# An attention loop in half steps, with score groups issued as pairs and no matmuls on a tile of ones

### What is the reference?

```python
for i in range(0, S, w2):                 # 8 windows of up to 64 tokens, 32 apart
    start, end = max(0, i - w4), min(S, i + window_size - w4)
    qw, kw, vw = q[:, start:end] * scale, k[:, start:end], v[:, start:end]
    attn = jax.nn.softmax(jnp.einsum('bqd,bkd->bqk', qw, kw), axis=-1)
    wo = jnp.einsum('bqk,bkd->bqd', attn, vw)
    # neighbouring windows overlap by half and are blended with a linear ramp
out = ctx @ wproj + bproj + residual      # 16 heads of 8 channels
```

### Which lines change?

- Two score groups, one of the upper and one of the lower partitions, are issued as one pair whose matmuls alternate between the two. A pair fills two banks; one maximum and one exponential of 1,024 elements a partition read them. Each kind of score has one such pair of banks, where it had two banks used in turn.
- The loop is written in half steps with the same order of work: transpose of the maxima, a pair of each kind, the products with the values, and again a pair of each kind. Transposed sums, context and projection of a sequence come later, partly in the next step.
- The calls of `keep_busy` in the loop go (2, 2 and 5 matmuls a step); of those ahead of the loop, 10 become 8.
- The bf16 parts and the turned maxima get two buffers; their semaphores are kept apart by buffer. The turned maxima always use the bank `pst`.
- The order of work on the other engines follows.

```diff
-        parts = sb("parts", [P, 3, 2, LINE], BF16)
         nm = sb("nm", [P, 8, H2])
         mp = sb("mp", [P, 2, 2, 2, H2], BF16)
-        mt = sb("mt", [4 * H2, S], BF16)
-        prob = [sb(f"prob{i}", [P, H2, 2, WIN]) for i in range(2)]
+        mt = [sb(f"mt{i}", [4 * H2, S], BF16) for i in range(2)]
+        prob = sb("prob", [P, 2, H2, 2, WIN])
         pvs = sb("pvs", [P, 4, P])
...
+            parts_of = [attention.enter_context(nc.sbuf_tensor(f"parts{i}", [P, 3, 2, LINE], BF16)) for i in range(2)]
...
-        bk = [ctx.enter_context(nc.psum_tensor(f"bank{i}", [P, 512], F32)) for i in range(8)]
-        psa, psb, (psv, pst), (w0b, w1b) = bk[0:2], bk[2:4], bk[4:6], bk[6:8]
+        psa, psb = [ctx.enter_context(nc.psum_tensor(f"pair{i}", [P, 2, 512], F32)) for i in range(2)]
+        bk = [pair[:, i, :] for pair in (psa, psb) for i in range(2)]
+        bk += [ctx.enter_context(nc.psum_tensor(f"bank{i}", [P, 512], F32)) for i in range(4, 8)]
+        (psv, pst), (w0b, w1b) = bk[4:6], bk[6:8]
...
             write_parts(1)
+            read_stacks(1)
             write_mrow(0, 0)
-            read_stacks(1)
+            write_parts(2)
...
             def step(b):
                 write_mrow(b, 1)
-                if b == 0:
-                    write_parts(2)
-                elif b + 2 < B:
+                if b + 2 < B:
                     read_stacks(b + 2)
                 if b + 1 < B:
                     write_mrow(b + 1, 0)
-                if b == 0:
-                    read_stacks(2)
                 if b + 3 < B:
                     write_parts(b + 3)
                 if b == B - 2:
...
-            def spans(g):
...
+            def spans(eo, sel):
+
+                return [(half, 32 * (4 * sel + 2 * half + eo)) for half in range(2)]
+
+            def scores_a(b, pair):
+
+                if pair == 0:
+                    pe.wait_ge(stack_ready[b % DEEP], after(stack_ready[b % DEEP], 96 * (b // DEEP + 1)))
+                pe.wait_ge(max_done, after(max_done, 4 * b + pair))
+                eo, sel, n = pair // 2, pair % 2, b % DEEP
                 for h2 in range(H2):
-                    for half, at in halves:
...
+                    for half, at in spans(eo, sel):
+                        for par in range(2):
+                            rows_ = slice(64 * par, 64 * par + ROWS)
+                            m = pe.matmul(psa[WIN * half:WIN * half + WIN, par, WIN * h2:WIN * h2 + WIN],
+                                          qst[n][eo][rows_, h2, at:at + WIN], kst[n][rows_, h2, at:at + WIN],
+                                          start=True, stop=True)
+                            if h2 == H2 - 1 and half == 1:
+                                m.then_inc(a_done, 1)
+
+            def scores_b(b, pair):
+
+                eo, sel, n = pair // 2, pair % 2, b % DEEP
+                if sel == 0:
+                    pe.wait_ge(mrow_ready[eo], after(mrow_ready[eo], 64 * (b + 1)))
+                pe.wait_ge(exp_done, after(exp_done, 4 * b + pair))
                 for h2 in range(H2):
-                    for half, at in halves:
-                        m = pe.matmul(bank[WIN * half:WIN * half + WIN, WIN * h2:WIN * h2 + WIN],
-                                      kst[n][rows_, h2, at:at + WIN], qst[n][eo][rows_, h2, at:at + WIN],
-                                      start=True, stop=True)
-                m.then_inc(b_done, 1)
-
-            def transpose_m(b, hf, bank):
+                    for half, at in spans(eo, sel):
+                        for par in range(2):
+                            rows_ = slice(64 * par, 64 * par + MROWS)
+                            m = pe.matmul(psb[WIN * half:WIN * half + WIN, par, WIN * h2:WIN * h2 + WIN],
+                                          kst[n][rows_, h2, at:at + WIN], qst[n][eo][rows_, h2, at:at + WIN],
+                                          start=True, stop=True)
+                            if h2 == H2 - 1 and half == 1:
+                                m.then_inc(b_done, 1)
+
+            def transpose_m(b, hf):
+
                 pe.wait_ge(mp_step, after(mp_step, 4 * b + 2 * hf + 2))
+                pe.wait_ge(norm_step, after(norm_step, 3 * (2 * b + hf - 2)))
                 for sel in range(2):
-                    m = pe.transpose(bank[0:32, 64 * sel:64 * sel + 64].bitcast(BF16),
+                    m = pe.transpose(pst[0:32, 64 * sel:64 * sel + 64].bitcast(BF16),
                                      mp[:, sel].rearrange("p c a h -> p (c a h)"), idb[:])
                 m.then_inc(mt_done, 1)
 
...
             def turn_sums(b, eo):
 
                 pe.wait_ge(pvs_ready, after(pvs_ready, 2 * b + eo + 1))
-                pe.wait_ge(norm_step, after(norm_step, 3 * (2 * b + eo)))
+                pe.wait_ge(mt_ready, after(mt_ready, min(2 * b + eo + 3, 2 * B)))
...
+            def half_step(b, eo):
+
+                ahead, prep, later = b + 1 < B, b + 3 < B, b + 4 < B
+                if eo == 0:
+                    transpose_m(b, 1)
+                elif ahead:
+                    transpose_m(b + 1, 0)
+                scores_b(b, 2 * eo)
+                if ahead:
+                    scores_a(b + 1, 2 * eo)
+                if eo == 0:
+                    if prep:
+                        pe.wait_ge(att_ready, after(att_ready, b - 1))
+                        project_qk(b + 3)
+                    if not ahead:
+                        turn_tokens(0)
+                    if b:
+                        turn_sums(b - 1, 1)
+                else:
                     if ahead:
-                        scores_a(b + 1, g)
...
+                        if prep:
+                            pe.wait_ge(qk_ready, after(qk_ready, 4 * (b + 4)))
+                        project_v(b + 1, 0)
+                        project_v(b + 1, 1)
+                    if b:
+                        project_out(b - 1)
+                    if not ahead:
+                        turn_tokens(1)
+                    turn_sums(b, 0)
+                probs_v(b, 2 * eo)
+                scores_b(b, 2 * eo + 1)
+                if ahead:
+                    scores_a(b + 1, 2 * eo + 1)
+                if eo == 0:
+                    if b:
+                        if prep:
+                            pe.wait_ge(qk_ready, after(qk_ready, 4 * (b + 4)))
+                        gather_context(b - 1)
+                elif later:
                     pe.wait_ge(v_ready, after(v_ready, 4 * (b + 2)))
-                    transpose_x(b + 3)
...
+                    transpose_x(b + 4)
+                elif not ahead:
                     turn_tokens(2)
-                probs_v(b, 3)
...
+                probs_v(b, 2 * eo + 1)
 
             for b in range(B):
-                step(b)
+                for eo in range(2):
+                    half_step(b, eo)
+            pe.wait_ge(late_loaded, after(late_loaded, 128))
+            first(0, 0)
+            turn_sums(B - 1, 1)
+            first(0, 1)
+            pe.wait_ge(att_ready, after(att_ready, B - 1))
+            gather_context(B - 1)
+            first(0, 2)
+            project_out(B - 1)
...
-            def exp(b, g):
-                act.wait_ge(b_done, after(b_done, 8 * b + g + 1))
-
-                act.wait_ge(pv_done, after(pv_done, 4 * b + g // 2 - 1))
-                act.activation(prob[g // 2 % 2][:, :, g % 2, :], psb[g % 2][:].rearrange("p (h q) -> p h q", h=H2),
+            def exp(b, pair):
+                act.wait_ge(b_done, after(b_done, 8 * b + 2 * pair + 2))
+
+                act.wait_ge(pv_done, after(pv_done, 4 * b + pair - 1))
+                act.activation(prob[:, :, :, pair % 2, :], psb[:].rearrange("p a (h q) -> p a h q", h=H2),
                                ACT.Exp).then_inc(exp_done, 1)
+
+            def copy_ctxt(b):
+                act.wait_ge(ctx_done, after(ctx_done, b + 1))
+                act.wait_ge(proj_done, after(proj_done, b))
+                act.activation(ctxt[:], w1b[:, PAD:PAD + S], ACT.Identity, bias=col[:, BV:BV + 1]
+                               ).then_inc(ctxt_ready, 1)
 
...
-            def maxima(b, g):
-                dve.wait_ge(a_done, after(a_done, 8 * b + g + 1))
-                dve.wait_ge(mp_step, after(mp_step, 4 * (b - 1) + 2 * (g // 4) + 2))
-                dve.tensor_reduce(nm[:, g, :], psa[g % 2][:].rearrange("p (h k) -> p h k", h=H2), AX_X, ALU.max,
+            def maxima(b, pair):
+
+                dve.wait_ge(a_done, after(a_done, 8 * b + 2 * pair + 2))
+                eo, sel = pair // 2, pair % 2
+                dve.wait_ge(mp_step, after(mp_step, 4 * (b - 1) + 2 * eo + 2))
+                groups = nm[:, 4 * eo:4 * eo + 4, :].rearrange("p (a s) h -> p a s h", a=2)[:, :, sel, :]
+                dve.tensor_reduce(groups, psa[:].rearrange("p a (h k) -> p a h k", h=H2), AX_X, ALU.max,
                                   negate=True).then_inc(max_done, 1)
 
             def copy_mt(b, hf):
```

(238 more changed lines are left out.)

48 lines of the change are left out of this document (11 added, 37 removed).

### What does the profiler show before the change?

One profiled execution on the slowest core, in us unless ns is written; L12 is line 12 of the kernel. 1 busy time (PEld: TensorE's weight loads), 2 busy tenths in 40 slices (PEclk: granted clock), 3 DMA queues, 4 the chain that ended last, 5 costly groups with the idle time before them and its releaser, 6 DMA issues.

```text
span 338.9 us, 10357 instructions
## 1 busy us (share of the span) xinstructions
PE 284.3 (84%) x4168; PEld 223.3 (66%) x4168; DVE 224.2 (66%) x634; ACT 141.1 (42%) x282; POOL 75.3 (22%) x116
## 2 busy tenths in 40 slices
PE   4865479599897988969998899887899989999992
PEld 2323356387775766747876787565697779778992
DVE  7554764466758376452645626498857898798986
ACT  1343136328354462734226235654536216624220
POOL 5453240311403141000101010215540024003020
PEclk9775558859789796995558557999989999999999
DMA  6107752377617365271710340000000000101011
GB/s 183 43 0 202 167 120 47 106 164 174 172 35 177 92 122 150 52 186 35 142 22 6 120 143 3 0 2 0 0 2 1 0 2 0 32 2 31 2 32 32
DMA packets 21902, 23.71 MB, mean 70 GB/s; under 512 B 3296, under 2 KB 18528, under 8 KB 21856
## 3 DMA queue, kind: packets, MB, share of 16 engines
q1 hardware_dynamic: 21856, 23.06, 27.2%
HBM read 14.67 MB, written 8.13 MB: 67 GB/s over the span
## 4 chain that ended last, share of the span: by engine, by line
PE 47%; DVE 17%; issue 9%; SPq 8%; DMA 8%; ACT 7%; POOL 2%; ACTq 0%; DVEq 0%; POOLq 0%
PE bank L655 6%; SPq L285 5%; PE bank L407 5%; PE bank L450 4%; DMA qst<-mt 4%; PE bank L371 4%; PE bank L430 3%; PE bank L392 3%; DVE xh L1032 3%; PE bank L440 3%; PE bank L637 3%; PE bank L639 3%; PE bank L638 3%; DVE acc L1371 2%; DMA vmsk<-in_vmask 2%
## 5 line engine op out<-in xcount | busy, mean ns | idle before, releaser
L1073 DVE TENSOR_REDUCE nm<-bank 128x8 f32<-128x512 f32 x64 | 43.6, 688 | 28.3 <-PE bank L392 28.2
L878 POOL TENSOR_TENSOR rs<-ve,mhalf 128x2 f32<-128x2 f32 (+1 forms) x24 | 19.4, 810 | 137.4 <-DVE ve L1029 130.6
L740 ACT ACTIVATE prob<-bank 128x512 f32<-128x512 f32 x64 | 36.6, 600 | 29.1 <-PE bank L407 28.6
L392 PE MATMUL bank<-kst,qst 48*64 48x64 bf16 x1024 | 32.5, 213 | 6.4 <-issue 4.3
L830 ACT ACTIVATE sg<-bank 128x512 f32<-128x512 f32 x32 | 18.9, 601 | 43.5 <-PE bank L639 42.0
L655 PEld LDWEIGHTS bank<-wds,hh 128*128 128x128 f32 x256 | 32.3, 191 | 7.0 <-issue 5.4
L655 PE MATMUL bank<-wds,hh 128*128 128x128 f32 x256 | 33.7, 277 | 2.8 <-DVE acc L1371 2.3
L392 PEld LDWEIGHTS bank<-kst,qst 48*64 48x64 bf16 x1024 | 25.4, 125 | 16.0 <-issue 13.3
L407 PE MATMUL bank<-qst,kst 50*64 50x64 bf16 x1024 | 31.0, 213 | 3.9 <-DMA qst<-mt 3.5
L430 PE MATMUL bank<-prob,vb 128*32 128x64 f32 x1024 | 27.8, 258 | 7.6 <-issue 4.7
L1371 DVE SCALAR_TENSOR_TENSOR acc<-bank,rt,acc 128x128 f32<-128x128 f32 x112 | 32.6, 341 | 1.2
(11 more groups left out here) (140 smaller groups left out, 498.8 us busy)
## 6 DMA issues: line engine op xcount, KB each, us to landing
qst<-stack_scratch SPq DMA_DIRECT2D x32, 216.0 KB, 4.8
stack_scratch<-parts SPq DMA_DIRECT2D x16, 216.0 KB, 2.5
kst<-stack_scratch SPq DMA_DIRECT2D x16, 216.0 KB, 5.0
stack_scratch<-parts SPq DMA_DIRECT2D x16, 144.0 KB, 2.4
stack_scratch<-parts SPq DMA_DIRECT2D x16, 72.0 KB, 2.1
qst<-mt SPq DMA_DIRECT2D x64, 4.0 KB
out_x<-fin SPq DMA_DIRECT2D x4, 256.0 KB, 2.3
xs<-in_x SPq DMA_DIRECT2D x1, 896.0 KB, 7.2
```

What stands on the lines that cost most here:

```text
L392: m = pe.matmul(psa[g % 2][WIN * half:WIN * half + WIN, WIN * h2:WIN * h2 + WIN], qst[n][eo][rows_, h2, at:at + WIN], kst[n][rows_, h2, at ...
L740: act.activation(prob[g // 2 % 2][:, :, g % 2, :], psb[g % 2][:].rearrange("p (h q) -> p h q", h=H2), ACT.Exp).then_inc(exp_done, 1)
L1073: dve.tensor_reduce(nm[:, g, :], psa[g % 2][:].rearrange("p (h k) -> p h k", h=H2), AX_X, ALU.max, negate=True).then_inc(max_done, 1)
```

### How fast was the old version?

| | |
|---|---|
| median of 3 runs | 341.01 us (338.57 to 344.02) |
| profiled execution | 340.69 us, span 338.9 us |
| TensorE matmul busy | 284.3 us, 84% of the span |
| VectorE, ScalarE, GpSimd busy | 224.2, 141.1, 75.3 us |
| mean granted TensorE clock | 0.832 of full speed |
| chain that ended last | PE 47%, DVE 17%, issue 9%, SPq 8%, DMA 8%, ACT 7% |

### What was predicted before the run?

TensorE was taken to bound the loop: about 16.7 us a step at full clock and 19.2 at half clock, 18 us half and half, eight times 1.8 or 14.5 us less. Predicted 326 us, range 309 to 347.

### Faster or slower?

The edit saved 9.2% of the run time.

| | before | after |
|---|---|---|
| median | 342.44 us (338.57 to 344.02, 4 runs) | 308.23 us (307.51 to 310.41, 4 runs) |
| profiled execution | 340.69 us, span 338.9 | 307.6 us, span 305.8 |
| TensorE matmul busy | 284.3 us (84%) | 238.8 us (78%) |
| mean granted clock | 0.832 | 0.893 |

The ratio is 0.908, with a 95% interval of 0.898 to 0.918. It compares fast executions alone, those within 1.5% of the fastest of their kernel, and comes to about 31 us; the medians differ by 34 us, the two profiled spans by 33 us.

What follows compares the result with a forecast made beforehand.

Steps and rivals of the forecast that it cites:

- TensorE bounds the loop: In the eight attention steps: TensorE works 15.99 of 19.5 us at nearly full clock, 21.96 of 22.3 at half clock.
- the store's wait: Store of the row of maxima: half a step (8 to 9 us) until use, so most of its wait should vanish.
- The transfer of 3.41 us: Store of the row of maxima: observed 3.41 us of transfer plus four issues ahead of it.
- Alternating rows: Score matmuls issued as pairs: nothing gained at the fast clock, up to 3 us a step at the slow one.
- 16.0 - 1.8: Full-clock step: 16.0 us of TensorE work less 1.8 for removed matmuls on ones; 2.5 given back makes about 16.7.
- The matmuls on ones: Nine matmuls a step on the tile of ones, removed from the loop: about 1.8 us a step saved.
- What is given back: Single-buffered bank pairs and the cut of the maxima ahead of each half step: 2 to 3 us a step lost.
- The strongest way to slower: Loop at half clock without matmuls on ones, single buffers adding 2 us: 22.3 us a step, about 361 us; slower 0.18.

### Why the prediction had the direction and half the size

**The main cause: the store of the row of maxima left the loop's chain; it carries about half of the gain.** With the transpose that starts this store moved, with its copy, from half a step ahead of its use to behind the next products with the values, and all else as changed, the kernel took 324.0 us, for 308.2 us as changed and 339.2 us before: 16 us hang on the place of the store, and 15 us came without it. Before, each half row of maxima was turned by TensorE, copied by VectorE, stored by four DMA issues of 0.64 us or more, the last of which landed 1.8 to 3.4 us after its start, and awaited by the next score matmuls. TensorE's work between was about as long as the store. In one step of 20.5 us the chain went twice through the store, 5.0 and 5.5 us; over seven steps the store was 28 of 138 us of it. After, the transpose stands half a step (about 8 us) ahead of the use, and the store is no longer on the loop's chain. A run on the kernel before agrees: two more small DMA issues ahead of each store made it 14 us slower (353.6 for 339.2 us), and TensorE's wait for the store grew from 3.5 to 17.3 us.

**The step that failed: "TensorE bounds the loop", with the store at nothing.** The bound was read from the busy share: 15.99 of 19.5 us at a fast clock, 21.96 of 22.3 us at half clock. The prediction named the store's wait and said that most of it should vanish, yet gave it no term in the sum; TensorE's visible waits for it were small (3.5 us in the loop). But an engine that waits little can still sit beside a way of the same length, and then a cut in its work alone turns into waiting: with the late store TensorE waited 26 us for it. The reverse holds as well. In six steps TensorE was busy for 105 us before, and these steps take 101 us in all after, at a granted clock not far off (0.78 and 0.83); so the store's place alone could hardly have given the gain either. The kernel before with only its store moved ahead wasn't tried. (The transfer of 3.41 us was also read as lying behind four issues; it includes the fourth.)

**Alternating rows: right that it helps, wrong about when.** Nothing was forecast for the fast clock and up to 3 us a step for the slow one, of which the sum took 2. At the fast clock 32 `scores_b` matmuls went from 0.69 to 0.37 us, and all score matmuls of a step from 6.8 to 3.9 us. This is most of what the sum missed in TensorE's work: it had 16.0 - 1.8, about 14.2 us a step at the full clock, and a step at full clock measured 10.97. With the groups of a pair issued one behind the other the changed kernel takes 316.4 us, 8 us more; 5.5 of them lie ahead of the loop, and in the loop 7.4 us of TensorE's work turned into 2.2 us of time. But that edit brought back only 1.2 of the 2.9 us of score matmuls a step, as upper and lower rows still follow each other closely. What the faster score matmuls are worth in full stays open.

**The matmuls on ones were priced at 1.8 us a step and are worth nothing here.** Put back into the changed kernel they leave its time (308.1 us): the granted clock of the loop was 0.94 with them and 0.85 without, and TensorE's busy time was the same, 82 and 83 us. Taken from the kernel before they cost it 10 us (351.3 us): the granted clock in its loop fell from 0.77 to 0.62, and TensorE's busy time rose from 122 to 131 us. So in the old order they more than paid for themselves through the clock.

**What is given back was about right.** 2 to 3 us a step were allowed for single buffers and for the cut of the maxima right ahead of each half step. TensorE's transposes of the maxima waited 16.0 us for that cut in 55 to 180 us, about 2 us a step. Part of this is the order of GpSimd's program: in one step the maximum was done at 136.5 us, but GpSimd was held until 138.9 us by a layer norm whose statistics came late from VectorE. Merging may have helped more than expected: with maximum and exponential split into two the kernel took 314.4 us, some 6 us more, which is not clear of noise.

**The strongest way to slower didn't happen.** It was a loop at half clock for want of the matmuls on ones; the loop's mean granted clock rose from 0.77 to 0.85.

In sum a step came to 16.8 us where 18 were forecast. Eight times the 3.1 us a step are 25 of the 33 us between the spans; the other 8 us, ahead of the first gathering and around the last, had no term at all. That the time came out so near the range is in part luck: the store and the alternation at the fast clock, put at nothing, were large, and a term that was counted, the matmuls on ones, was worth nothing. The measured parts needn't add up: moving the store back, undoing the alternation in part, or splitting the merged instructions costs 16, 8 and some 6 us, each with the others in place. The second buffers and the earlier start weren't tried alone.

### What carries over to other kernels?

Before pricing cuts in the busiest engine's work, follow the chain through one step and look for a circle: a result that leaves the engine, takes a fixed way through other queues and comes back to it. If the work between leaving and coming back is about as long as the way, the engine hardly seems to wait, yet a cut in its work turns into waiting; the way has to be started earlier as well. Here the other changes gave 15 us with the store on the chain, and moving it gave 16 us more. An experiment that undoes a change should be checked in its trace for how much it undid: here the score matmuls went back by less than half. A matmul that only keeps the engine busy is to be tried again whenever the order changes: here the same nine a step were worth 10 us in one order and nothing in the other.

### What did the runs show of the hardware?

- Score matmuls that alternate between upper and lower rows and write to two banks start about 10 ns apart at the full clock. The timeline of the changed kernel (start, us, what) has 64 of them in the 0.67 us from 55.02 to 55.69:

```profile
55.02 0.45 PE L405 MATMUL pair<-qst,kst 50*64 50x64 bf16 x32
55.30 0.46 PE L389 MATMUL pair<-kst,qst 48*64 48x64 bf16 x32
55.69 2.06 PE L371 MATMUL bank<-wa,x1v 128*128 128x128 f32 x8
```

 The Trainium skill, page "TensorE: Matmul & The Clock Gate", section "Wait — 56ns, not 53.3ns?", says that starts don't come closer than about 25 ns however small the matmul. In the kernel before, matmuls of the same rows keep near to that (32 in 0.69 us, 22 ns each); those of alternating rows don't, and the measurement decides. The Trainium skill, page "TensorEngine Tiling (Array Packing)", section "Key Properties", says that different tiles can load and multiply in parallel, with which this agrees.
- With the 63 matmuls on ones taken out of seven steps of the kernel before, the granted clock there was 0.62 for 0.77, with TensorE busy for 131 of 151 us.
- A store of four 4 KB pieces took 3.8 to 5.5 us on the chain of the kernel before: three issues of about 0.64 us or more, one behind the other, and 1.8 to 3.4 us from the start of the fourth until it landed.
